# Reordered set-up, split products, and softmax attention's weights split within linear attention's last units

**Profile.** How to read it: one execution, slowest core, us unless ns; L and a number is a source line. 1 busy time by engine, 2 the same in 40 slices (tenths; PEclk the granted TensorE clock), 3 DMA queues, 4 the chain that set the end, 5 groups by cost and what they waited for, 6 DMA issues and landing times.

```text
span 1462.5 us, 30992 instructions
## 1 busy us (share of the span) xinstructions
PE 1187.3 (81%) x10362; PEld 835.8 (57%) x10362; DVE 1078.8 (74%) x2986; ACT 868.3 (59%) x2116; POOL 911.1 (62%) x722
## 2 busy tenths in 40 slices
PE   5774888888884799999999999999999984487840
PEld 2333656666663557666666666666666653466730
DVE  5766778888875688878988889888898865243436
ACT  3444455565543588887877878778787772132210
POOL 1226877777752465555586675866768555477773
PEclk8886999999996799999999999999999997698885
DMA  9999990000010223222232332322223211677737
GB/s 329 409 408 409 404 121 2 2 2 2 2 45 2 64 73 80 75 75 72 66 90 77 81 83 67 93 77 81 79 70 93 77 55 44 170 233 203 215 107 235
DMA packets 143915, 178.16 MB, mean 122 GB/s; under 512 B 23568, under 2 KB 106032, under 8 KB 143632
## 3 DMA queue, kind: packets, MB, share of 16 engines
q1 hardware_dynamic: 127200, 152.32, 34.3%
q0 software_dynamic: 7104, 14.66, 2.8%
q10 hardware_dynamic: 9456, 9.21, 2.2%
HBM read 58.98 MB, written 87.78 MB: 100 GB/s over the span
## 4 chain that ended last, share of the span: by engine, by line
PE 38%; DVE 25%; POOL 15%; issue 13%; ACT 4%; DMA 3%; SPq 1%; DVEq 0%; POOLq 0%; ACTq 0%
PE bank L945 27%; POOL y_rows L637 7%; PE pt_banks L1197 5%; PE pt_banks L945 3%; DVE sq_qkn L1534 2%; DVE slab_q L1649 2%; DVE work L1522 2%; POOL x_rows L628 2%; POOL k_hl L580 1%; DVE q_hl L1640 1%; POOL x_rows L594 1%; DVE slab_q L1635 1%; PE bank L1075 1%; DVE ctx_t L1677 1%; POOL q_hl L580 1%
## 5 line engine op out<-in xcount | busy, mean ns | idle before, releaser
L574 POOL TENSOR_TENSOR slab_k<-slab_q 128x512 f32<-128x512 f32 x128 | 210.6, 1664 | 198.4 <-DVE slab_q L1635 197.0
L1649 DVE CUSTOM_DVE_ANT_0 slab_q<-bank,const 128x128 f32<-128x128 f32 (+2 forms) x384 | 181.4, 510 | 88.6 <-PE bank L945 86.5
L806 ACT ACTIVATE slab_v<-pt_banks 128x256 f32<-128x256 f32 (+3 forms) x256 | 179.8, 703 | 112.0 <-PE pt_banks L1197 107.9
L801 ACT ACTIVATE slab_q<-slab_q,low 128x128 f32<-128x128 f32 (+2 forms) x384 | 219.2, 574 | 10.2 <-DVE low L1649 10.1
L1635 DVE TENSOR_TENSOR slab_q<-slab_k,rope 128x1024 f32<-128x1024 f32 x128 | 161.4, 1261 | 3.1 <-DMA slab_k<-slab_k 3.0
L945 PE MATMUL bank<-slab_v,mod_store 128*64 128x512 f32 (+3 forms) x1024 | 154.1, 443 | 8.9 <-issue 8.9
L945 PE MATMUL bank<-k_hl,q_hl 64*128 64x256 f32 (+2 forms) x1152 | 153.1, 371 | 8.5 <-POOL k_hl L580 7.3
L1197 PE MATMUL pt_banks<-const,slab_q 128*128 128x128 f32 x1024 | 152.2, 282 | 4.6 <-ACT slab_v L806 4.6
L637 POOL DMA_INDIRECT y_rows<-slab_v,slab_q x126 | 121.6, 965 | 51.9 <-issue 38.1
L540 POOL TENSOR_SCALAR work<-work,small 128x512 f32<-128x512 f32 x64 | 131.2, 2050 | 29.0 <-ACT work L734 25.1
L1197 PEld LDWEIGHTS pt_banks<-const,slab_q 128*128 128x128 f32 x1024 | 111.0, 141 | 43.4 <-issue 23.9
(11 more groups left out here) (305 smaller groups left out, 2631.7 us busy)
## 6 DMA issues: line engine op xcount, KB each, us to landing
x_rows<-slab_x SPq DMA_DIRECT2D x5, 13000.0 KB, 79.7
slab_k<-slab_k SPq DMA_DIRECT2D x512, 64.0 KB, 2.1
mod_store<-inv_rows SPq DMA_DIRECT2D x128, 128.0 KB
w_in<-w_rows SPq DMA_DIRECT2D x64, 128.5 KB
slab_q<-x_rows SPq DMA_DIRECT2D x126, 65.0 KB
w_in<-w_rows ACTq DMA_DIRECT2D x62, 128.5 KB
w_rows<-in_w SPq DMA_DIRECT2D x2, 2048.0 KB, 55.2
picks<-y_rows SPq DMA_DIRECT2D x4, 768.0 KB, 4.8
```

Source lines behind the costliest of these rows:

```text
L574: nc.gpsimd.tensor_tensor((q_rot, k_rot)[which][:, u % 2, :], part[:, 2 * which, :], part[:, 2 * which + 1, :], ALU.add).then_inc((q_ready ...
L801: nc.scalar.activation(pr, pr, ACT.Exp, bias=low[:, t, h:h + 1], scale=-1.0, accum_out=rsum[:, u % 2, t, h:h + 1]).then_inc(p_exp, 1)
L806: nc.scalar.activation(pt[:, :, 0:t + 1, t * P:(t + 1) * P], pt_banks[:, :, 0:(t + 1) * P].rearrange("p h (k q) -> p h k q", q=P), ACT.Cop ...
L1649: v.tensor_tensor_reduce(out=prob[t][:, h, :], in0=bank[3 + h][:, score_cols(t)], in1=mask_b[:, SEQ - n:SEQ], scale=1.0, scalar=3e38, op0= ...
```

**Old kernel.**

| what | value |
|---|---|
| median of 3 runs | 1465.46 us (1465.41 to 1471.99) |
| the profiled execution: own time, span | 1464.27 us, 1462.5 us |
| mean granted clock of TensorE | 0.922 of full speed |
| busy: PE, DVE, ACT, POOL | 81%, 74%, 59%, 62% |
| DMA rate 80 to 160 us; 200 to 220 us; 220 to 400 us | 408; 87; 2 GB/s |
| first clip of a feature (DVE) | 118.30 us |
| second step of the first batch's normalisation in linear attention (DVE) | 199.70 us |
| last divide of linear attention ends (DVE) | 446.86 us |
| last residual of linear attention begins (DVE) | 450.83 us |
| first products of softmax attention (PE), by the chain of waits | 471.40 us |

**Task.**

```python
mod = (silu(c) @ wmod).reshape(8, 6, 1, 128)
sa, ca, ga, sb, cb, gb = (mod[:, i] for i in range(6))
ga = (2 * (ga >= 0) - 1) * maximum(abs(ga), 0.25)      # gb likewise
h = layernorm(x) * (1 + ca) + sa                       # x: 8 x 512 x 128
q, k, v = split(h @ Wqkv + bqkv)                       # 16 heads of 8
# features of q and k, 2 nodes x 32:
arg  = clip(normalised @ omega * sqrt(2 s) - s, -20, 20)
feat = exp(arg) / sqrt(32) * sqrt(weight)
# causal linear attention: out = (qf . cumsum(kf v)) / (qf . cumsum(kf))
x = x + ga * (out @ Wout + bout)
h = layernorm(x) * (1 + cb) + sb
x = x + gb * ffn(h)       # ffn: softmax attention (16 heads of 64, rotary q and k), experts
```

**Patch.**

`w_hl` now lies over other tiles: `angles` and `wa_out` change places in memory, so that the high part of `w_hl` covers tiles that the last four units don't read. The scaling and the high part are made by ACT in units 60 to 62 instead of behind the last unit; POOL's subtraction waits for the last products and the last state. The first statistics of x stand ahead of the wait for constants. The sign work on the second gate (`away_from_zero(5)`) goes from the entry of linear attention to behind the last divide. The q features of the first set get their floor on DVE. The bias products on PE come after the first features. In each unit, the turn of the last output stands between two halves of the next products.

```diff
...
-SU_NODE, SU_COS, SU_STEPS = 4, 27, 34
+SU_NODE, SU_COS, SU_STEPS = 4, 27, 29
 ROUND = 12582912.0
...
         wa_qkv = sb("wa_qkv", [P, 3 * D], where=wa)
-        wa_out = sb("wa_out", [P, D], where=wa)
         omega_bd = sb("omega_bd", [P, APAIR * P], where=wa)
...
         thirty2nds = sb("thirty2nds", [64, P], where=wa)
+        angles = sb("angles", [P, 2, SEQ], where=wa)
+        wa_out = sb("wa_out", [P, D], where=wa)
         work = sb("work", [P, HALF * HP * SEQ], where=wa)
...
         wmod = work[:, 24 * D:30 * D]
-        angles = sb("angles", [P, 2, SEQ], where=wa)
         ang, turns = angles[:, 0], angles[:, 1]
...
             pool.wait_ge(v_saved, NB)
-            pool.wait_ge(su_dve, SU_STEPS)
+            pool.wait_ge(su_dve, SU_COS)
+            for f, c in early_clips[:HP]:
+                clip_below(f, c)
             for t in range(TB):
                 set_v(t)
-            for f, c in early_clips:
+            for f, c in early_clips[2 * HP:]:
                 clip_below(f, c)
...
                     output_bias(norm_at(n, N_BIAS))
-            pool.wait_ge(w_split, 2)
+            pool.wait_ge(w_split, 3)
+            pool.wait_ge(aw_done, 2 * AUNITS)
+            pool.wait_ge(st_done, states(AUNITS - 1))
             nc.gpsimd.tensor_tensor(w_hl[:, 1, :, 0:2].bitcast(F32R), w_src[:, :, 0:2], w_hl[:, 0, :, 0:2], ALU.subtract)
...
                 if n == NB:
-                    act.wait_ge(su_dve, SU_NODE)
-                    nc.scalar.activation(root2s, root2s, ACT.Sqrt).then_inc(su_sin, 1)
-            act.wait_ge(su_pool, 3)
+                    act.wait_ge(su_pool, 3)
+                    nc.scalar.activation(c_e[:, 0:1], eps_col, ACT.Sqrt)
             act.wait_ge(ln_var, 1)
             nc.scalar.activation(std[:], mv[:, :, 1], ACT.Sqrt, bias=eps_col).then_inc(ln_std, 1)
+            act.wait_ge(su_dve, SU_NODE)
+            nc.scalar.activation(root2s, root2s, ACT.Sqrt).then_inc(su_sin, 1)
             def save_h(g):
...
-            act.wait_ge(su_dve, SU_STEPS)
-            act.wait_ge(su_sin, 3)
+            act.wait_ge(su_sin, 1)
             act.wait_ge(v_saved, NB)
...
                     norm_squares(norm_at(n, N_SQUARE))
-            act.wait_ge(ld_wqkv, 16)
-            nc.scalar.activation(w_src[:, :, 0, :], w_src[:, :, 0, :], ACT.Copy, scale=-0.125).then_inc(w_split, 1)
+                if n == AUNITS - 4:
+                    act.wait_ge(ld_wqkv, 16)
+                    nc.scalar.activation(w_src[:, :, 0, :], w_src[:, :, 0, :], ACT.Copy, scale=-0.125).then_inc(w_split, 1)
+                    act.wait_ge(w_split, 1)
+                    act.wait_ge(aw_done, 2 * (AUNITS - 4))
+                for w in range(2):
+                    if n == AUNITS - 3 + w:
+                        nc.scalar.activation(w_hl[:, 0, 4 * w:4 * w + 4].bitcast(F32R), w_src[:, 4 * w:4 * w + 4],
+                                             ACT.Copy).then_inc(w_split, 1)
             save_att(NB - 1)
-            act.wait_ge(x1_done, NB)
-            act.wait_ge(w_split, 1)
-            nc.scalar.activation(w_hl[:, 0].bitcast(F32R), w_src, ACT.Copy).then_inc(w_split, 1)
             deviation(NB - 1)
...
-            def products(n):
+            def products(n, chunks=range(HP)):
...
                     pe.wait_ge(aw_ready, 2 * n)
-                for c in range(HP):
+                for c in chunks:
                     for par in range(2):
...
+            pe.wait_ge(qknT_saved, 2 * NB)
+            features(0)
             pe.wait_ge(ld_wb, 48)
...
             m.then_inc(ob_done, 1)
-            pe.wait_ge(qknT_saved, 2 * NB)
-            for f in range(3):
-                features(f)
+            features(1)
+            features(2)
             products(0)
...
                 if n + 1 < AUNITS:
-                    products(n + 1)
+                    products(n + 1, range(HP // 2))
                 if n:
                     turn_o(n - 1)
+                if n + 1 < AUNITS:
+                    products(n + 1, range(HP // 2, HP))
                 if t == 0 and s + 1 < SETS:
...
+            dve.wait_ge(ld_x, 32)
+            moments(None, NT, a1_dve, 1, ln_var)
+
             dve.wait_ge(ld_const, 64)
             link(v.tensor_scalar(root2s, cols[:, K_NODE:K_NODE + 1], 0.0, 2.0, ALU.max, ALU.mult), su_dve, SU_NODE)
-            dve.wait_ge(ld_x, 32)
-            moments(None, NT, a1_dve, 1, ln_var)
-
             brow = rows[0:64, R_BQKV:R_BQKV + 3 * D]
...
-            sg = kf[:, 0, 0:2].rearrange("p c q -> p (c q)").rearrange("p (b d) -> p b d", d=D)
-            mg = angles[:].rearrange("p j q -> p (j q)").rearrange("p (b d) -> p b d", d=D)
+            early = (kf[:, 0, 0:2].rearrange("p c q -> p (c q)").rearrange("p (b d) -> p b d", d=D),
+                     angles[:].rearrange("p j q -> p (j q)").rearrange("p (b d) -> p b d", d=D))
+            late = tuple(sq_qkn[:, i].rearrange("p t (k d) -> p (t k) d", d=D) for i in range(2))
             setup = count_from(SU_NODE + 1)
...
-            def away_from_zero(k):
+            def away_from_zero(k, sg, mg):
                 g = mod_all[:, :, k, :]
...
-            away_from_zero(2)
+            away_from_zero(2, *early)
             v.engine_nop().then_inc(su_modfix, 1)
...
             phase(1, 0.0)
-            away_from_zero(5)
-            dve.wait_ge(su_sin, 3)
-            link(v.tensor_scalar(rope[:, 1, :], rope[:, 1, :], const[:, C_SIGN:C_SIGN + 1], None, ALU.mult), su_dve, SU_STEPS - 1)
-            link(v.tensor_scalar(bias_qkv[:, :, 0], bias_qkv[:, :, 0], -0.125, None, ALU.mult), su_dve, SU_STEPS)
-
-            dve.wait_ge(ob_done, 1)
-            v.tensor_tensor(rows[:, R_OB:R_OB + D], rows[:, R_OB:R_OB + D], bank[7][:, 3 * P:4 * P], ALU.add)
             dve.wait_ge(v_saved, NB)
-            dve.wait_ge(su_sin, 3)
+            dve.wait_ge(su_sin, 1)
...
-            for f, c in early_clips:
+            for f, c in early_clips[:HP]:
+                clip_above(f, c)
+            dve.wait_ge(su_sin, 3)
+            set_up(v.tensor_scalar(rope[:, 1, :], rope[:, 1, :], const[:, C_SIGN:C_SIGN + 1], None, ALU.mult))
+            set_up(v.tensor_scalar(bias_qkv[:, :, 0], bias_qkv[:, :, 0], -0.125, None, ALU.mult))
+            dve.wait_ge(ob_done, 1)
+            v.tensor_tensor(rows[:, R_OB:R_OB + D], rows[:, R_OB:R_OB + D], bank[7][:, 3 * P:4 * P], ALU.add)
+            for f, c in early_clips[HP:2 * HP]:
+                clip_above(f, c)
+            for f, c in early_clips[HP:2 * HP]:
+                dve.wait_ge(exp_done, f * HP + c + 1)
+                v.tensor_scalar(qf[:, f // 2, c], qf[:, f // 2, c], EXP_LOW, wfeat, ALU.max, ALU.mult).then_inc(qw_ready, 1)
+            for f, c in early_clips[2 * HP:]:
                 clip_above(f, c)
...
             divide(AUNITS - 1)
+            away_from_zero(5, *late)
             residual(NB - 1)
...
             norm_scale(NB - 2)
-            dve.wait_ge(w_split, 2)
+            dve.wait_ge(w_split, 3)
             v.tensor_tensor(w_hl[:, 1, :, 2].bitcast(F32R), w_src[:, :, 2], w_hl[:, 0, :, 2], ALU.subtract)
```

**Outcome.** Faster: a run takes 1.3% less time than it did.

The changed kernel takes 1447.13 us (median of 4 runs, 1444.77 to 1450.63), the kernel before 1465.43 us (median of 4, 1461.16 to 1471.99). The ratio is 0.9871, with a 95% interval of 0.9843 to 0.9900: 18 us less, inside the range that was forecast, 6 us above the forecast itself. The profiled execution is the slowest of the four (1450.63 us, span 1448.5 us, granted clock 0.920), so the traces show 14.0 us of it. Busy shares hardly moved: PE 83%, DVE 74%, ACT 60%, POOL 63%.

What follows compares the result with a forecast made beforehand. The prediction took one chain through DVE, POOL and PE to set the time before the softmax stage. Its terms, 15.5 + 6 + 3 = 24.5 us, took 1465.5 to 1441 us, range 1431 to 1452.

Steps and rivals of the forecast that it cites:

- the entry of linear attention: Before the first products: sign work leaves and DVE makes the q floors, so the products come about 13 us earlier.
- The start: Statistics of x at the kernel's head: x in by about 9 us, statistics some 6 us earlier, gain about 5.5 us.
- The cap by the zero fill: Normalising the first batch needs the `x_rows` zero fill ended, near 186 us; 15.5 of 18.5 us gained would pass.
- The units: Linear attention units: turning the output between product halves brings the division forward; 0.12 us for each of 50, 6 us.
- The end: Behind the last units: weights copy and POOL's subtraction leave, about 5.5 us; sign work costs some back, net 3 us.

**Why the prediction was right, and which sizes were off.**

**The main cause of the gain** is the entry of linear attention, where the sign work on the second gate left DVE and the floors of the first q features went from POOL to DVE. From the end of the q, k, v stage to the first products of features it took 24.8 us before and 12.4 us after, and 12.4 to 12.5 us in all four other variants that kept this part. With the floors of the first q features put back on POOL (8.26 us there, 2.35 us on DVE) that stretch was 20.3 us, and the kernel took 1456.15 us, ratio 0.9927 (0.9904 to 0.9950), against 0.9871 (0.9843 to 0.9900) with them on DVE. With the sign work back in front as well it was 24.1 us, and the kernel took 1454.09 us, 7 of the 18 us gained. So in the stretch 7.9 us are the floors and 3.8 us the sign work; in the totals only the floors can be seen. The forecast said 13 us; this step held.

**The start was mis-sized.** The forecast had x in by 9 us, read off the moment at which the next load could issue, and took 5.5 us. x was in at 12.2 us; the statistics moved by 3.2 us and the first normalised rows by 3.0 us. That a later load could issue did not mean that the earlier one had landed. At the end of the q, k, v stage only 1.0 us of it showed, where identical programs scatter by 4.6 us.

**The cap by the zero fill was real, and mis-sized.** ACT's squares of the first batch have to wait for the end of the zero fill. The forecast put that end near 186 us, worked out from the DMA rate, and the squares of the kernel before at about 203 us, so 15.5 us of the 18.5 us won ahead of them would pass. In the trace of the kernel before, the squares stood at 205.1 us, and the fill's last completion mark came at 193.4 us, though fifteen of its last sixteen were in by 185.3 us. ACT was at the wait at 204.5 us, so there was room for 11 us only. The gain that arrived was no larger. It was 13.4 us at the first products and 10.8 us at the first saved output: the products now meet PE at half clock, and three operations that took 1.19, 1.14 and 0.66 us take 2.08, 2.09 and 1.11 us. At the squares it was 10.4 us (194.79 us), 0.4 us behind the fill's last mark at 194.3 us. The squares lost nothing, as they began 0.63 us behind the start of the exponential ahead of them in this trace and in the one before. But hardly more than 0.4 us of further gain could have passed there, by these times.

**What the forecast did not have** was a pause of PE. PE stopped for 2.44 us in the midst of a run of transposes, then worked at half clock: from there to the saved output 14 it took 5.3 us, against 3.0 us for the same work at full clock. The gain fell from 10.4 to 5.0 us in one unit. With the start of the copies of the experts' weights put off by 66 us the pause left that place, output 14 came 3.7 us earlier (198.59 us for 202.24 us, though output 13 had been 1.5 us later), and pauses of 6.00 and 1.49 us appeared where the copies then ran. So the copies cause the pause. The path shows in the traces too. Within runs of like matmuls the eight traces have eleven stops of over 0.7 us. Counted over PE's recorded weight loads, matmuls and waits, each of the eleven stands behind record 2241, 2497, 2753, 4289 or 4545, all whole multiples of 256 apart. Each ended 1.2 to 2.2 us after a packet of 16,384 bytes of the instruction queue had ended, and the packet that came at 187.5 us with the copies put off came at 193.7 us here. So PE stood still because its next instructions came late. The Trainium skill, "Runtime: NRT & Kernel Launch", section "Instruction fetch mechanics", says that each engine's instructions are refilled in blocks of 16 KiB, 256 instructions, over a DMA queue of its own while it works, and that this is mostly hidden; the packets' size and the spacing of the stops agree, and under these copies it was not hidden. The kernel before has such a stop too, of 1.14 us at 214 us.

**The units.** The forecast gave 0.12 us a unit, 6 us for 50, for the turn of the output between two halves of the products. From output 14 to the last the gain grew by 5.3 us, but that near agreement is partly luck. With the products in one piece, PE's waits for the division over 158 us were 13.1 us in 24 waits again, against 4.5 us in 5, and the 39 units from output 24 on took 187.9 us against 183.1 us. With some 1.2 us taken off for each 3.4 us at half clock, the split is worth an estimated 0.05 to 0.06 us a unit, half of the forecast. The rest is that the clock fell less often, in traces too few to call it a rule.

**The end.** The forecast was 5.5 us gained by splitting the weights early, less 2.5 us for the sign work and its collision with POOL, net 3 us; the traces gave 2.8 us. With the entry put back, so that no sign work stood at the end, the last stretch took 20.8 us against 23.3 us in the changed kernel and 26.1 us before: 5.3 us gained, 2.5 us paid. With the weights split late and the sign work left at the end it took 27.0 us. The collision is plain: the first sign operation took 2.33 us for 0.69 us and ended just behind POOL's subtraction of 4.59 us. The Trainium skill, "SBUF — State Buffer", section "Terms", says that DVE and GpSimd share a pair of ports under a lock and the loser is blocked for the whole instruction. The 5.23 us of before agree, and so does this 2.33 us; but the three small operations of the division went on inside the same subtraction at their usual 0.17 to 0.22 us, so not every DVE operation is held up.

**The sum.** Forecast: 15.5 us ahead of the fill's end, 6 us for the units and 3 us for the end, 24.5 us in all, 1441 us. In the traces: 5.0 us up to output 14, 5.3 and 2.8 us, and 0.9 us behind, 14.0 us; by the medians 18.3 us, 1447.13 us. The time fell within the range although the largest term came out at a third of its size, with a pause that the forecast did not have. The profiled run is the slowest of its kernel. Whether a milder pause is what makes the others up to 6 us faster stays open, as each kernel has one profile. The totals alone prove only the whole change and the floors; the other parts are shown by their stretches.

**What to carry to other kernels.**

A gain at one point is worth what is left of it a few stages on, so follow it along named moments of the two traces: here 13.4 us became 10.4, then 5.0. When idle time is cut ahead of PE, its first work may run at half clock. A DMA rate that falls does not say that the transfer has ended: here one of sixteen completion marks came 8 us behind the others. And DMA copies, here in packets of 512 bytes, can stop an engine that neither reads nor waits for them. So look in the trace for pauses inside a run of like instructions, and try such copies where PE has nothing to do, or in larger packets; no run here tried either.

**What was not expected of the hardware.**

- PE paused for 1.1 to 6.0 us within straight runs of transposes or matmuls, labelled "issue", once or twice in seven of the eight traces (0.84 us in the eighth), always a multiple of 256 records from the other pauses. All came while the copies of the experts' weights were under way, in packets of 512 bytes and, for the biases behind them, of 4 bytes. These copies moved 154 GB/s at a DMA share of 1.19 where the zero fill moved 404 GB/s at 1.03.
- The last completion mark of the zero fill came 8 us behind the other fifteen of its load in the traces of both kernels (193.4 and 194.3 us, for 185.3 and 186.4 us), while the copies ran beside it. With the copies put off it came at 189.8 us.
- The same program up to the end of the q, k, v stage ended it at 107.8 to 112.4 us in six traces.
